# Delta's addition on GpSimd, a redrawn step, and the norm and router logits of twelve tiles inside the layer stack

## The chip, the cores and the metric

One core of a Trainium2 chip runs the whole program. Its engines work side by side, each through its own instruction list in order, and wait for one another by semaphores: TensorE (PE, matmuls into PSUM), VectorE (DVE), ScalarE (ACT), GpSimd (POOL, here from SBUF to SBUF), and SyncE (SP), which only issues DMAs. The metric is the device time of one launch in microseconds, the median of several runs.

## The reference, cut to what matters

The input is 32 sequences of 256 tokens with 128 features. Four Mamba layers, a residual and a norm, then a mixture of eight experts with one expert per token, and again a residual and a norm:

```python
for i in range(4):                                   # _mamba_layer
    u, z = split(x @ wi.T); u = silu(causal_conv(u, cw, cb))     # 256 channels
    dt, Bm, Cm = split(u @ wx.T)                     # 64, 16, 16
    delta = softplus(dt @ wdt.T + bdt)               # ln(1 + e^-|v|) + relu(v)
    h[t] = exp(delta * A) * h[t-1] + delta * u * Bm  # 16 states per channel
    y = (sum_n h * Cm + u * Dp) * silu(z)
    x = y @ wo.T
x = layernorm(x0 + x)
route = sigmoid(x @ Wr + br); e = argmax(route)
x = layernorm(x + max(route) * gelu(x @ W1[e]) @ W2[e])
```

All of it is float32, except that B is split exactly into three bfloat16 parts for its broadcast.

## The kernel before

**Tiles and steps.** The 8192 tokens are 16 tiles of 512 (two sequences each). A step is one layer of one tile; 64 steps follow each other in rounds of 16: four tiles (STREAMS) take turns, so a tile's next layer comes four steps later. Each engine but SP runs `run_steps`: steps 0 and 1 written out, a hardware loop of three turns of 16 steps, the last 14 steps written out.

**A step** has 16 slots, one for each state n. DVE makes dbu (`inputs`, L868: du times B of state n, which PE has broadcast into the one bank `ps_b`, L479), one state ahead, and scans over time (L879), which needs the decays exp(delta A) from ACT (`decay`, L720, two halves, two buffers). For the four states ON_POOL, POOL makes dbu instead (L1075), from a B that DMA has broadcast. POOL multiplies each scan's result by C (`weigh`, L1065). PE sums the 16 products and the skip term in PSUM (`sum_states`, L487, three slots late). After slot 3 DVE multiplies the finished sum of the previous step by silu(z) (`gate`, L851).

**The next step's inputs** are made in the same slots, at places given by constants. PE projects u with the convolution's taps (L416, `AT_U0`, `AT_U1`), z (L444), x (giving B, C and dt; L452), subtracts the parts of the split (L463) and projects delta (L472), all through the one bank `ps_j`, which ACT empties each time. ACT also does both Silus (L667, L672, with a table load ahead and one behind) and the softplus (L701, L702, L706, L710). DVE adds the softplus's two parts to delta (`make_delta`, L839, slot `AT_SUM`), POOL makes du (L1057, `AT_DU`). The order in a slot is that of the code. Rings of four (dbu, h_state, ch) and eight (C) limit how far engines drift apart.

**After a tile's last layer** PE projects it transposed (L406) and DVE adds it to `residual` in SBUF (L859), in four steps of each round. The input is loaded to `residual` by one DMA of 4 MB at the start, behind the weights; one of 4.7 MB zeroes `sorted_x`; SP loads the third and later x tiles behind both (L331).

**After the stack** DVE takes mean and variance of 64 blocks in two halves (L919, L924), POOL the power -1/2 (L1106), DVE centres and scales each tile (L937, L941), PE transposes it (L567), ACT copies, PE makes the logits (L574). Routing follows on DVE (from L948), POOL scatters the rows by expert (L1115), and 18 groups of four blocks go through their expert, gelu, second norm and scatter (L596 to L1133).

## Time and profile before

| | |
|---|---|
| median of 3 runs | 3862.51 us (3860.05 to 3863.45) |
| the profiled execution's own time | 3860.51 us |
| its span, first to last instruction | 3858.7 us |
| layer stack, first product to last gate | 98.94 to 3523.79 us |
| norm and logits, up to routing | 3527.88 to 3588.40 us |
| granted TensorE clock, mean | 0.971 |

The profile is one execution. "Busy" is the time between an instruction's start and its end; instructions in a row on one engine overlap a little, so the pace is read from start to start. "[0.69 <-ACT ps_decays L720]" behind a row says that the engine sat idle for 0.69 us before it, and what ended that.

### The profile page before, as it was taken

To read this page: it belongs to the slowest core of one execution; us is meant where nothing else is said; L and a number is where in the kernel's file an instruction comes from. 1 tells how busy PE (TensorE), PEld (TensorE's weight loads), DVE (VectorE), ACT (ScalarE), POOL (GpSimd) and SP (SyncE) were. 2 spreads that over 40 slices of the span, in tenths; PEclk is the share of its full clock that TensorE was granted. 3 is DMA by queue.
4 is the path that set the end of the run, shared out by engine and by line. 5 is a ranking of instruction groups with operands and counts; after the bars stand their busy time and mean duration, and the time that the engine had idled before them with its cause. 6 is when DMAs were issued, how large, how long until landed. Compare 5 with 4: busy or idle time off the path is not lost. (4 is left out here: it accounts for less than half of the span.)

```text
span 3858.7 us, 37088 instructions
## 1 busy us (share of the span) xinstructions
PE 3295.1 (85%) x8972; PEld 1454.8 (38%) x8972; DVE 3455.8 (90%) x2525; ACT 2333.2 (60%) x3512; POOL 3369.3 (87%) x1563
## 2 busy tenths in 40 slices
PE   2889989899898988999889998999988999886276
PEld 1333333333333333333333333333333333334276
DVE  0999999999999999999999999999999999998145
ACT  1666666666666666666666666666666666662044
POOL 0999999999999999999999999999999999995457
PEclk9999999999999999999999999999999999997588
DMA  7333333333333333333333333333333333332111
GB/s 192 94 94 103 102 103 102 93 104 106 105 102 93 102 103 103 103 93 107 105 103 102 91 103 103 102 104 93 103 102 100 102 94 99 103 100 71 33 53 54
DMA packets 223507, 378.24 MB, mean 98 GB/s; under 512 B 25222, under 2 KB 52233, under 8 KB 222896
## 3 DMA queue, kind: packets, MB, share of 16 engines
q1 hardware_dynamic: 218928, 367.25, 33.0%
q0 software_dynamic: 4352, 8.47, 0.7%
q8 instruction: 82, 1.34, 0.1%
q14 instruction: 145, 1.19, 0.1%
HBM read 358.17 MB, written 17.97 MB: 97 GB/s over the span
## 5 line engine op out<-in xcount | busy, mean ns | idle before, releaser
L1065 POOL TENSOR_TENSOR ch<-h_state,c_bcast 128x1024 f32<-128x1024 f32 x1024 | 2462.5, 2422 | 237.3 <-DVE h_state L879 234.4
L879 DVE TENSOR_TENSOR_SCAN h_state<-ps_decays,dbu 128x1024 f32<-128x1024 f32 x1024 | 2317.3, 2278 | 76.3 <-ACT ps_decays L720 76.3
L487 PE MATMUL ps_sum<-ch,ident_sb 128*128 128x512 f32 x4096 | 1920.3, 596 | 21.2 <-DVE gated L851 20.6
L720 ACT ACTIVATE ps_decays<-delta,a_sb 128x510 f32<-128x510 f32 x2048 | 1322.2, 679 | 934.7 <-DVE h_state L879 932.5
L487 PEld LDWEIGHTS ps_sum<-ch,ident_sb 128*128 128x128 f32 x4096 | 763.1, 190 | 848.7 <-issue 816.8
L868 DVE TENSOR_TENSOR dbu<-du,ps 128x1024 f32<-128x1024 f32 x768 | 922.3, 1201 | 31.5 <-PE ps L479 31.5
L1075 POOL TENSOR_TENSOR dbu<-du,b_bcast 128x1024 f32<-128x1024 f32 x256 | 602.8, 2355 | 0.1
L479 PE MATMUL ps<-bc_parts,sel_sb 96*128 96x512 bf16 x768 | 296.0, 385 | 274.7 <-DVE dbu L868 273.6
L416 PE MATMUL ps<-layer_in,w_tap_sb 128*128 128x512 f32 (+3 forms) x1024 | 483.4, 595 | 3.0 <-ACT sp_relu L702 1.4
L416 PEld LDWEIGHTS ps<-layer_in,w_tap_sb 128*128 128x128 f32 x1024 | 195.8, 191 | 251.0 <-issue 249.2
L479 PEld LDWEIGHTS ps<-bc_parts,sel_sb 96*128 96x128 bf16 x768 | 74.1, 97 | 568.6 <-DVE dbu L868 402.0
L1057 POOL TENSOR_TENSOR du<-delta,u 128x1024 f32<-128x1024 f32 x64 | 150.5, 2352 | 95.6 <-DVE delta L839 95.6
L656 ACT ACTIVATE sp_relu<-ps,chan_sb 128x512 f32<-128x512 f32 x128 | 87.9, 687 | 199.9 <-PE ps L416 199.8
L444 PE MATMUL ps<-layer_in,w_z_sb 128*128 128x512 f32 x256 | 139.5, 627 | 33.6 <-ACT sp_exp L662 32.4
L839 DVE TENSOR_TENSOR delta<-sp_relu,sp_exp 128x1024 f32<-128x1024 f32 x64 | 86.8, 1356 | 90.6 <-ACT sp_exp L710 90.6
L472 PE MATMUL ps<-dt_rows,w_delta_sb 64*128 64x512 f32 x256 | 145.5, 649 | 2.2 <-ACT sp_relu L702 1.4
L1115 POOL DMA_INDIRECT sorted_x<-residual,x_stage x64 | 62.3, 973 | 72.3 <-DVE residual L1004 53.1
L452 PE MATMUL ps<-u,w_x_sb 128*128 128x512 f32 x256 | 120.9, 594 | 3.0 <-ACT u L667 3.0
L494 PE MATMUL ps_sum<-u,skip_sb 128*128 128x512 f32 x256 | 120.3, 592 | 0.0
L662 ACT COPY sp_exp<-ps 128x512 f32<-128x512 f32 x128 | 74.3, 580 | 62.8 <-PE ps L444 62.8
L1013 DVE TENSOR_SCALAR du<-h_state 128x512 f32 x36 | 15.7, 437 | 100.5 <-PE ps_sum L617 91.9
L392 PE MATMUL ps<-gated,w_out_sb 128*128 128x512 f32 x192 | 95.2, 618 | 0.0
(115 smaller groups left out, 2047.4 us busy)
## 6 DMA issues: line engine op xcount, KB each, us to landing
c_bcast<-bc_hbm SPq DMA_DIRECT2D x1024, 256.0 KB, 3.3
b_bcast<-bc_hbm SPq DMA_DIRECT2D x256, 256.0 KB, 4.0
sorted_x<-zero_rows SPq DMA_DIRECT2D x1, 4680.0 KB, 44.6
c_bcast<-sorted_x SPq DMA_DIRECT2D x18, 260.0 KB, 2.8
x_stage<-in_x SPq DMA_DIRECT2D x16, 256.0 KB, 4.1
bc_hbm<-dt_rows SPq DMA_DIRECT2D x64, 64.0 KB, 3.1
h_state<-in_conv_w SPq DMA_DIRECT2D x1, 2048.0 KB, 8.4
h_state<-in_w SPq DMA_DIRECT2D x1, 2048.0 KB, 8.6
```

The lines of the kernel that those rows point to most:

```text
L416: last = pe.matmul(of_sequences(ps_j[:, :])[:, :, shift:SEQ], w_tap_sb[:, layer_of(k), D_CONV - 1 - shift, h * P:(h + 1) * P], of_sequence ...
L444: pe.matmul(ps_j[:, :], w_z_sb[:, layer_of(k), h * P:(h + 1) * P], layer_in[:, k % STREAMS, :], start=True, stop=True).then_inc(z_mm, 1)
L452: last = pe.matmul(ps_j[:, :], w_x_sb[:, layer_of(k), h, :], u[:, k % 2, h, :], start=(h == 0), stop=(h == HALVES - 1))
L472: pe.matmul(ps_j[:, :], w_delta_sb[DT_ROWS, layer_of(k), h * P:(h + 1) * P], dt_rows[DT_ROWS, :], start=True, stop=True).then_inc(delta_mm, 1)
L479: pe.matmul(ps_b[:, :], sel_sb[:, n, :], bc_parts[:, k % 2, :], start=True, stop=True).then_inc(b_ready, 1)
L487: last = pe.matmul(ps_y[h], ident_sb[:, :], ch[:, n % RING, h, :], start=(n == 0), stop=(n == D_STATE - 1))
L720: act.activation(ps_decays[:, n % 2, h * T:(h + 1) * T].rearrange("p (s t) -> p s t", s=SPT)[:, :, 1:SEQ], delta[:, k % 2, h, :].rearrange ...
L868: dve.tensor_tensor(dbu[:, n % RING, :].rearrange("p (h t) -> p h t", h=HALVES), du[:, k % 2], ps_b[:, :].unsqueeze(1).to_broadcast([P, HA ...
L879: dve.tensor_tensor_scan(h_state[:, n % RING, :], ps_decays[:, n % 2, :], dbu[:, n % RING, :], 0.0, ALU.mult, ALU.add).then_inc(scanned, 1)
L1057: pool.tensor_tensor(du[:, k % 2], delta[:, k % 2], u[:, k % 2], ALU.mult).then_inc(du_ready, 1)
L1065: pool.tensor_tensor(ch[:, n % RING], h_state[:, n % RING, :].rearrange("p (h t) -> p h t", h=HALVES), c_bcast[:, n % C_RING, :].unsqueeze ...
L1075: pool.tensor_tensor(dbu[:, n % RING, :].rearrange("p (h t) -> p h t", h=HALVES), du[:, k % 2], b_bcast[:, i, :].unsqueeze(1).to_broadcast ...
```

## The change

- **Delta** is added on POOL, after its weighing in slot 9, and no longer on DVE in slot 12.
- **The step is redrawn**: the places change; POOL makes dbu of states 2, 4, 8 and 12 instead of 2, 6, 9 and 12, four states ahead. State 2 is shared: DVE makes its first 128 channels, POOL the others, so PE broadcasts B for 13 states instead of 12. The first half of z goes through `z_raw`, the second straight from PSUM through Silu. The skip term is summed in slot 10. The second part of a u projection stands ahead of the sum in slot 15.
- **Norm and logits early**: for the 12 tiles of the first three rounds ACT computes sum, squares, power -1/2 (as exp(-ln/2)) and scaled rows in slots 12 to 15 of steps 2 to 5 of the next round. PE transposes them in slot 12 and makes the logits in slot 13 of steps 3 to 6, through `ps_j`; ACT copies the logits out in slot 14. In these steps the next u projection stands in slot 14 instead of 13 and waits for that copy. Four tiles are left for after the stack.
- **The start**: the first x tile and the first layer's weights are loaded first, and tile 0 starts on them. The load of `residual` is split in 16, two a step from step 1, the zeroes in nine parts from step 9.
- **Loops**: PE and ACT have all 64 steps written out; DVE and POOL the first 18 and the last 14, with a loop of two turns between.
- **The end**: the last group's second norm is put on POOL between the scatters of the group before.
- `a_exp`, `minus_sb` and `expert_of` now share memory with other buffers.

The diff, cut to its core:

```diff
-AT_U0 = (14, 15)
+AT_U0 = (13, 15)
 AT_U1 = (0, 1)
 AT_TAKE_U0, AT_TAKE_U1 = 0, 2
 AT_Z, AT_TAKE_Z = 2, 3
-AT_SILU = 4
-AT_X, AT_HIGH = 6, 6
+AT_SILU = 3
+AT_X, AT_HIGH = 5, 6
 LOADED_AHEAD = C_RING
-AT_REST, AT_MID, AT_REST2, AT_LOW = 7, 8, 8, 9
-AT_DELTA, AT_PARTS = 9, 10
-AT_EXP, AT_LN = 11, 12
-AT_SUM, AT_DU = 12, 12
+AT_REST, AT_MID, AT_REST2, AT_LOW = 6, 6, 7, 7
+AT_DELTA, AT_PARTS = (7, 9), 9
+AT_EXP, AT_LN = 10, 10
+AT_SUM, AT_DU = 9, 11
...
-ON_POOL = (2, 6, 9, 12)
-SKIP_AT = 4
-ON_DVE = tuple(n for n in range(D_STATE) if n not in ON_POOL)
-POOL_AHEAD = 3
+ON_POOL = (2, 4, 8, 12)
+SHARED = 2
+SKIP_AT = 10
+ON_DVE = tuple(n for n in range(D_STATE) if n not in ON_POOL or n == SHARED)
+POOL_AHEAD = 4
...
+AT_NORM, AT_XT, AT_LOGITS, AT_TAKE_LG = (12, 13, 14, 15), 13, 13, 14
+NORM_AT = range(2, 2 + STREAMS)
+LOGITS_AT = range(3, 3 + STREAMS)
...
+ZERO_PARTS, ZERO_FROM = 9, 9
+RESIDUAL_PER_STEP = 2
...
-            for s in range(2):
+            for s in range(2 + ROUND):
                 step(s, s)
-            with eng.Fori(0, steps // ROUND - 1) as j:
+            with eng.Fori(0, steps // ROUND - 2) as j:
                 for k in range(2, 2 + ROUND):
-                    step(j * ROUND + k, k)
+                    step(j * ROUND + (ROUND + k), k)
             for s in range(steps - ROUND + 2, steps):
                 step(s, s % ROUND)
...
+            sp.dma_start(x_stage[:, 0], x_t[0]).then_inc(x_loaded[0], 16)
+            for dst, src in ((ident_sb[:, :], ident), (w_u_sb[:, 0:1], w_u[:, 0:1]), (conv_place(0, 1), conv_rows(0, 1)),
+                             (chan_sb[:, :, :, :], chan)):
+                sp.dma_start(dst, src).then_inc(w_first, 16)
+            for dst, src in ((w_z_sb[:, :, :], w_z), (w_x_sb[:, :, :, :], w_x), (minus_sb, minus),
...
+                for t in range((s - 1) * RESIDUAL_PER_STEP, s * RESIDUAL_PER_STEP):
+                    if 0 <= t < tiles:
+                        load_residual(t)
+                if ZERO_FROM <= s < ZERO_FROM + ZERO_PARTS:
+                    zero_part(s - ZERO_FROM)
...
+            def transpose_early(s, t):
+
+                pe.wait_ge(in_ready, s + STREAMS)
+                pe.wait_ge(x1_early, t + 1)
+                for b in range(BLK):
+                    last = pe.transpose(ps_j[:, b * P:(b + 1) * P],
+                                        x1[:, t * BLK + b, :], ident_sb[:, :])
+                last.then_inc(xt_early, 1)
+
+            def logits_early(t):
+                pe.wait_ge(x1t_early, t + 1)
+                for b in range(BLK):
+                    last = pe.matmul(ps_j[:, b * EXPERTS:(b + 1) * EXPERTS], x1_t_early[:, b * P:(b + 1) * P], w_r_sb[:, :],
+                                     start=True, stop=True)
+                last.then_inc(lg_mm_early, 1)
...
+                    else:
+                        pe.wait_ge(in_ready, min(max(p + 2, STREAMS - 1), steps) if isinstance(p, int) else p + 2)
+                    if makes_logits(p - 2, k - 2):
+                        pe.wait_ge(lg_taken, tile_before(p - 2, k - 2, LOGITS_AT[0]) + 1)
+                    elif layer_of(k - 3) == LAYERS - 1 and not (isinstance(p, int) and p < 3):
...
+                    if n == AT_U0[1] and not is_last(s, 2):
+                        finish_u(s + 2, k + 2, 0)
...
                     if n == AT_OUT and layer_of(k - 1) == LAYERS - 1 and not is_step(s, 0):
                         project_out(s - 1)
-                    if not is_last(s, 2):
-                        if n == AT_U0[0]:
-                            project_u(s + 2, k + 2, 0)
-                        if n == AT_U0[1]:
-                            finish_u(s + 2, k + 2, 0)
...
+                    if n == AT_OUT and makes_logits(s, k):
+                        transpose_early(s, tile_before(s, k, LOGITS_AT[0]))
+                    if n == AT_LOGITS and makes_logits(s, k):
+                        logits_early(tile_before(s, k, LOGITS_AT[0]))
+                    if n == AT_U0[0] + makes_logits(s, k) and not is_last(s, 2):
+                        project_u(s + 2, k + 2, 0)
+
+            pe.wait_ge(w_first, 16 * FIRST_DMAS)
+            project_in(0, 0)
...
-            def take_z(p, h):
-                if h == 0:
-                    wait(act, delta_ready, p)
-                act.wait_ge(z_mm, 2 * p + h + 1)
-                act.copy(z_raw[:, h, :], ps_j[:, :]).then_inc(z_taken, 1)
+            def take_z(p):
+                wait(act, delta_ready, p)
+                act.wait_ge(z_mm, 2 * p + 1)
+                act.copy(z_raw[:, :], ps_j[:, :]).then_inc(z_taken, 1)
 
...
-                act.wait_ge(z_taken, 2 * p + 2)
-                act.activation(z_gate[:, k % 2], z_raw[:, :, :], ACT.Silu).then_inc(z_ready, 1)
+                act.wait_ge(z_mm, 2 * p + 2)
+                act.activation(z_gate[:, k % 2, 1, :], ps_j[:, :], ACT.Silu).then_inc(z_taken, 1)
+                act.wait_ge(z_taken, 2 * p + 1)
+                act.activation(z_gate[:, k % 2, 0, :], z_raw[:, :], ACT.Silu).then_inc(z_ready, 1)
...
+            def norm_early(t, part):
+
+                if part == 0:
+                    act.wait_ge(res_done, t + 1)
+                    act.wait_ge(eps_set, 1)
+                    for b in range(BLK):
+                        last = act.activation(unread[:, b, :], row_of_tile(t, b), ACT.Identity, scale=-1.0 / D_MODEL,
+                                              accum_out=minus_mean[:, b:b + 1])
+                    last.then_inc(early_s, 1)
+                if part == 1:
+                    act.wait_ge(early_s, t * 5 + 1)
+                    for b in range(BLK):
+                        last = act.activation(unread[:, b, :], row_of_tile(t, b), ACT.Square, bias=minus_mean[:, b:b + 1],
+                                              accum_out=square_sum[:, b:b + 1])
+                    last.then_inc(early_s, 1)
+                if part == 2:
+                    act.wait_ge(early_s, t * 5 + 2)
+                    act.activation(rstd, square_sum, ACT.Ln, scale=1.0 / D_MODEL, bias=eps_sb[:, 0:1]).then_inc(early_s, 1)
+                    act.wait_ge(early_s, t * 5 + 3)
+                    act.activation(rstd, rstd, ACT.Exp, scale=-0.5).then_inc(early_s, 1)
+                    act.wait_ge(early_s, t * 5 + 4)
+                    for b in range(BLK):
+                        last = act.activation(shift[:, b:b + 1], minus_mean[:, b:b + 1], ACT.Identity, scale=rstd[:, b:b + 1])
+                    last.then_inc(early_s, 1)
+                if part == 3:
+                    act.wait_ge(early_s, t * 5 + 5)
+                    for b in range(BLK):
+                        last = act.activation(row_of_tile(t, b), row_of_tile(t, b), ACT.Identity, scale=rstd[:, b:b + 1],
+                                              bias=shift[:, b:b + 1])
+                    last.then_inc(x1_early, 1)
+
+            def take_xt_early(t):
+                act.wait_ge(xt_early, t + 1)
+                act.copy(x1_t_early, ps_j[:, :]).then_inc(x1t_early, 1)
+
+            def take_lg_early(t):
+                act.wait_ge(lg_mm_early, t + 1)
+                act.copy(lg_early[:, t * BLK * EXPERTS:(t + 1) * BLK * EXPERTS], ps_j[:, 0:BLK * EXPERTS]).then_inc(lg_taken, 1)
...
+                if makes_logits(s, k):
+                    dve.wait_ge(lg_mm_early, tile_before(s, k, LOGITS_AT[0]) + 1)
+                if norms(s, k):
+                    dve.wait_ge(x1_early, tile_before(s, k, NORM_AT[0]) + 1)
...
+                mine = 1 if n == SHARED else HALVES
+                dve.tensor_tensor(dbu[:, n % RING, 0:mine * T].rearrange("p (h t) -> p h t", h=mine), du[:, k % 2, 0:mine],
+                                  ps_b[:, :].unsqueeze(1).to_broadcast([P, mine, T]), ALU.mult).then_inc(dbu_ready, 1)
...
-                    if n == AT_SUM and not is_last(s):
-                        make_delta(s + 1, k + 1)
...
+            dve.wait_ge(lg_taken, early_tiles)
+            dve.tensor_tensor(blocks_of(lg)[:, of_early], blocks_of(lg_early[:, :]),
+                              b_r_sb[:, :].unsqueeze(1).to_broadcast([P, early_tiles * BLK, EXPERTS]), ALU.add)
+            dve.wait_ge(lg_mm, STREAMS)
+            dve.tensor_tensor(blocks_of(lg)[:, of_late], blocks_of(ps_lg[:, :])[:, of_late],
+                              b_r_sb[:, :].unsqueeze(1).to_broadcast([P, STREAMS * BLK, EXPERTS]), ALU.add).then_inc(routed, 1)
...
+            def make_delta(p, k):
+                pool.wait_ge(sp_ln, p + 1)
+                pool.tensor_tensor(delta[:, k % 2], sp_relu[:, :, :], sp_exp[:, :, :], ALU.add).then_inc(delta_ready, 1)
...
+                    if n == AT_SUM and not is_last(s):
+                        make_delta(s + 1, k + 1)
...
+            for g in range(groups - 1):
                 rstd2(g)
                 if g >= BEHIND:
                     scatter_out(g - BEHIND)
-            for g in range(groups - BEHIND, groups):
-                scatter_out(g)
+            scatter_out(groups - 3)
+            scatter_out(groups - 2, range(2))
+            rstd2(groups - 1)
+            scatter_out(groups - 2, range(2, GROUP))
+            scatter_out(groups - 1)
```

## Rows read from the trace of the kernel before

**Rows 1.** The page, busy us (share) xinstructions, whole span.

```profile
PE 3295.1 (85%) x8972; PEld 1454.8 (38%) x8972; DVE 3455.8 (90%) x2525; ACT 2333.2 (60%) x3512; POOL 3369.3 (87%) x1563
```

**Rows 2.** Windows from gate to gate: us; busy of PE, PEld, DVE, ACT, POOL; PEclk; DMA.

```profile
1821.98:1875.88 53.90, 49.05 (x131) 21.04 (x131) 51.99 (x32) 34.98 (x52) 49.87 (x21) 1.00 0.37 104
3106.14:3159.62 53.48, 48.15 (x115) 19.43 (x115) 51.41 (x32) 34.98 (x52) 49.80 (x21) 1.00 0.35 100
```

**Rows 3.** Timeline of DVE, one step: start, us, what, [idle before <- releaser].

```profile
1821.98 1.20 DVE L851 TENSOR_TENSOR gated<-ps_sum,z_gate 128x1024 f32<-128x1024 f32 x1
1823.10 1.21 DVE L868 TENSOR_TENSOR dbu<-du,ps 128x1024 f32<-128x1024 f32 x1
1824.23 4.46 DVE L879 TENSOR_TENSOR_SCAN h_state<-ps_decays,dbu 128x1024 f32<-128x1024 f32 x2
1828.61 1.20 DVE L868 TENSOR_TENSOR dbu<-du,ps 128x1024 f32<-128x1024 f32 x1
...
1833.81 2.29 DVE L879 TENSOR_TENSOR_SCAN h_state<-ps_decays,dbu 128x1024 f32<-128x1024 f32 x1 [0.69 <-ACT ps_decays L720]
...
1851.31 1.36 DVE L839 TENSOR_TENSOR delta<-sp_relu,sp_exp 128x1024 f32<-128x1024 f32 x1 [0.31 <-ACT sp_exp L710]
...
1855.92 0.66 DVE L859 TENSOR_TENSOR residual<-ps,residual 128x512 f32 x1
```

**Rows 4.** Groups by line, whole span: busy us, mean ns, idle before.

```profile
L1065 POOL TENSOR_TENSOR ch<-h_state,c_bcast 128x1024 f32<-128x1024 f32 x1024 | 2462.5, 2422 | 237.3 <-DVE h_state L879 234.4 <-PE ps_sum L487 1.0
L879 DVE TENSOR_TENSOR_SCAN h_state<-ps_decays,dbu 128x1024 f32<-128x1024 f32 x1024 | 2317.3, 2278 | 76.3 <-ACT ps_decays L720 76.3
...
L868 DVE TENSOR_TENSOR dbu<-du,ps 128x1024 f32<-128x1024 f32 x768 | 922.3, 1201 | 31.5 <-PE ps L479 31.5
```

**Rows 5.** Timeline of POOL in the same step, and du's group by line.

```profile
1814.03 6.99 POOL L1065 TENSOR_TENSOR ch<-h_state,c_bcast 128x1024 f32<-128x1024 f32 x3
...
1846.89 7.99 POOL L1065 TENSOR_TENSOR ch<-h_state,c_bcast 128x1024 f32<-128x1024 f32 x3
...
L1057 POOL TENSOR_TENSOR du<-delta,u 128x1024 f32<-128x1024 f32 x64 | 150.5, 2352 | 95.6 <-DVE delta L839 95.6
```

**Rows 6.** Timeline of PE, a sum, and the broadcast two groups later.

```profile
1703.37 1.88 PE L487 MATMUL ps_sum<-ch,ident_sb 128*128 128x512 f32 x4
...
1706.80 0.38 PE L479 MATMUL ps<-bc_parts,sel_sb 96*128 96x512 bf16 x1
```

**Rows 7.** Timeline of ACT in that step, and a group by line.

```profile
1845.54 1.30 ACT L720 ACTIVATE ps_decays<-delta,a_sb 128x510 f32<-128x510 f32 x2 [0.72 <-DVE h_state L879]
...
1849.02 1.28 ACT L720 ACTIVATE ps_decays<-delta,a_sb 128x510 f32<-128x510 f32 x2
...
L814 ACT ACTIVATE z_gate<-delta,x_stage 128x128 f32<-128x128 f32 x40 | 18.9, 487 | 6.7 <-POOL x_stage L1128 6.7
```

**Rows 8.** Timeline after the stack, and two groups by line.

```profile
3527.88 6.27 DVE L919 BATCH_NORM_STATS2 z_gate<-residual 128x6 f32<-128x128 f32 x32
...
3548.25 1.11 PE L567 MATMUL ps_decays<-ident_sb,residual 128*128 128x128 f32 x4 [21.13 <-DVE residual L941]
...
3588.40 0.69 DVE L948 TENSOR_TENSOR du<-ps,b_r_sb 128x512 f32<-128x512 f32 x1 [18.64 <-PE ps L574]
...
L1106 POOL TENSOR_TENSOR z_gate<-z_gate 128x32 f32<-128x32 f32 x2 | 10.9, 5454 | 0.2
...
L937 DVE TENSOR_TENSOR residual<-residual,z_gate x16 | 11.0, 686 | 0.2 <-issue 0.2
```

**Rows 9.** Timeline of the stretch before the stack, all engines.

```profile
22.12 1.65 DVE L906 TENSOR_SCALAR skip_sb<-ident_sb,chan_sb 128x128 f32<-128x128 f32 x8
...
59.53 1.09 PE L388 MATMUL ps<-ident_sb,x_stage 128*128 128x128 f32 x4 [38.22 <-DMA x_stage<-in_x]
...
61.38 6.22 PE L416 MATMUL ps<-layer_in,w_tap_sb 128*128 128x512 f32 x8 [0.77 <-ACT layer_in L648]
...
98.94 1.22 DVE L868 TENSOR_TENSOR dbu<-du,ps 128x1024 f32<-128x1024 f32 x1 [2.98 <-PE ps L479]
```

More of the change, by code:

```diff
@@ L173, in layer_stack_moe @@
         x1_prob = residual[:, :, D_MODEL:D_MODEL + 1]
+        a_exp = gated[:, 0, 0:LAYERS * HALVES * D_STATE]
+        x1_t_early = gated[:, 0, :]
+        unread = gated[:, 1, :].rearrange("p (b d) -> p b d", b=BLK)
+        minus_mean, square_sum, rstd, shift = [norm[:, i, :] for i in range(4)]
         x1_id = residual[:, :, D_MODEL + 1:ROW].bitcast(I32)
@@ L290, in tile_of, with norms, makes_logits, tile_before @@
             return round_of(s, k) * STREAMS + k % STREAMS
+        def norms(s, k):
+            return k % ROUND in NORM_AT and not (isinstance(s, int) and s < ROUND)
+        def makes_logits(s, k):
+            return k % ROUND in LOGITS_AT and not (isinstance(s, int) and s < ROUND)
+        def tile_before(s, k, first):
+            rounds_before = (s - ROUND) // ROUND if isinstance(s, int) else (s - (ROUND + k)) // ROUND + k // ROUND
+            return rounds_before * STREAMS + (k % ROUND - first)
         block = ctx.enter_context(nc.Block())
@@ L353, in _ @@
                 load_c(0, 0, n)
+            for t in range(3, STREAMS + 1):
+                load_x(t, t - 2)
             for s in range(steps):
@@ L554, in _ @@
                 project_delta(0, 0, h)
+            for p in range(1, STREAMS - 1):
+                project_in(p, p)
             project_u(1, 1, 0)
             finish_u(1, 1, 0)
-            run_steps(pe, step)
+            for s in range(steps):
+                step(s, s)
             for n in range(D_STATE - LAG, D_STATE):
@@ L579, in _ @@
             transpose_x1(0, 0)
-            for t in range(1, tiles):
+            for t in range(1, STREAMS):
                 transpose_x1(t, t % 2)
                 logits(t - 1, 1 - t % 2)
-            logits(tiles - 1, 1)
+            logits(STREAMS - 1, 1)
             pe.wait_ge(order_loaded, 16)
@@ L779, in _ @@
             softplus_ln(0)
+            act.wait_ge(w_loaded, 16 * WEIGHT_DMAS)
+            act.activation(a_exp[:, :], a_sb[:, :], ACT.Exp).then_inc(a_neg, 1)
+            act.wait_ge(a_neg, 1)
+            act.mul(a_sb[:, :], a_exp[:, :], -1.0).then_inc(a_ready, 1)
+            for p in range(1, STREAMS - 1):
+                take_in(p, p)
             act.wait_ge(a_ready, 1)
             act.wait_ge(zeroed, 2)
-            run_steps(act, step)
+            for s in range(steps):
+                step(s, s)
             def take_x1_t(t, i):
@@ L788, in take_x1_t @@
                 act.copy(x1_t[i], ps_t[i]).then_inc(xt_ready, 1)
-            take_x1_t(0, 0)
-            take_x1_t(1, 1)
-            with act.Fori(1, tiles // 2) as j:
-                for i in range(2):
-                    take_x1_t(j * 2 + i, i)
+            for t in range(STREAMS):
+                take_x1_t(t, t % 2)
             act.wait_ge(routed, MAX_FOUND)
@@ L856, in add_residual @@
                 dve.wait_ge(out_mm, t + 1)
[L857 removed]
+                dve.wait_ge(residual_loaded, 16 * tiles)
                 rows = residual[:, bass.ds(t * BLK, BLK), 0:D_MODEL]
@@ L946, in _ @@
[L946 to L949 removed]
+            dve.wait_ge(rstd_s, 1)
+            for t in range(early_tiles, tiles):
+                tile_rows = residual[:, t * BLK:(t + 1) * BLK, 0:D_MODEL]
+                dve.tensor_tensor(tile_rows, tile_rows, ln_mv[:, t * BLK:(t + 1) * BLK, 0:1].to_broadcast([P, BLK, D_MODEL]),
+                                  ALU.subtract).then_inc(centred, 1)
+                dve.wait_ge(centred, t - early_tiles + 1)
+                dve.tensor_tensor(tile_rows, tile_rows,
+                                  ln_rstd[:, t * BLK:(t + 1) * BLK].unsqueeze(2).to_broadcast([P, BLK, D_MODEL]),
+                                  ALU.mult).then_inc(x1_ready, 1)
@@ L1136, in scatter_out @@
                         ).then_inc(out_scattered[g % GROUP_BUFS], 16)
-            for g in range(groups):
+            for g in range(groups - 1):
                 rstd2(g)
```

171 lines of the change are left out of this document (84 added, 87 removed).

## Prediction

> **What bounds the kernel now.** Four views were read: the page's busy shares, the granted clock and busy time of single steps, the groups by line, and then DVE's, POOL's, PE's and ACT's timelines over one step of the layer stack, and the stretches before and after the stack.
>
> The page shows four engines loaded at once: DVE 90%, POOL 87%, PE 85% [rows 1]. The stack is 64 steps (16 tiles x 4 layers), and the distance from one step's gate (L851) to the next is its period: 53.90 us in a step with a residual addition, 53.48 us near the end; in these windows DVE works 52.0 and 51.4 us, POOL 49.9 and 49.8, PE 49.1 and 48.2, ACT 35.0, at a granted clock of 1.00 [rows 2]. So DVE sets the pace, POOL and PE run 4 to 5 us behind it, and ACT is a third idle.
>
> What DVE does in a step, by start-to-start times (busy intervals overlap by 0.08): two scans and their pair in 4.38, so 2.19 a scan; 1.12 for the gate, 1.13 for a product dbu [rows 3]. With 16 scans, 12 products (1.115), the gate and the delta addition (1.36 busy, so 1.28) this is 35.1 + 13.4 + 1.1 + 1.3 = 50.9; a residual addition adds 0.58 [rows 3]. 53.90 - 50.9 - 0.6 = 2.4 us are waits. The groups say which: the scan has 76.3 us of idle before it, all put down to ACT's decays, the product 31.5 us put down to PE's B broadcast [rows 4], and each delta addition waits 0.31 for ACT's logarithm [rows 3]. Over 64 steps that is 1.2 + 0.5 + 0.3 = 2.0 a step; the rest is the restart after a wait, which loses the 0.08 overlap.
>
> POOL waits 234.4 us for scans, 3.7 a step [rows 4]: it isn't the bound. But three of its products take 6.99 us in one place and 7.99 us where DVE's delta addition (1851.31) falls into them [rows 5]: that addition, which reads two SBUF tensors, holds POOL up by 1.0 us.
>
> **The step, part by part.** *Delta to POOL* removes from DVE 1.28 and the wait of 0.31 + 0.08. On POOL it is an elementwise operation of du's form and size, 2.35 busy [rows 5], 2.32 start to start. What stands behind it on POOL is two weighings, du and everything after; du feeds DVE's first product of the next step.
>
> *State 2 shared* gives DVE half a product. No row shows half a product; the nearest is the residual addition, 512 columns, PSUM and SBUF, 0.66 busy, 0.58 start to start [rows 3]. Bounds: 0.52 (half of the pure 1.115, less nothing for its start) to 1.115. I take 0.60. POOL is relieved of 1.16, PE gets one more broadcast (0.38 [rows 6]).
>
> *POOL's sum*: 16 weighings, 3 whole B products, du, delta = 21 operations x 2.32 (6.99 for three, last one unshortened) + 1.2 = 49.9 us, and the 1.0 of hold-up is gone.
>
> *DVE's sum without waits*: 35.1 + 13.4 + 0.6 + 1.1 = 50.2. That is 3.1 under 53.3. Whether the waits go hangs on the redrawn order; I walked one step through with DVE at no-wait pace (slot n: product n+1, scan n; slots of 3.3 us, 2.2 where POOL makes the product).
> - ACT: two table loads and both Silus stood in slot 4, now in slot 3, where DVE has the gate (1.12) as well; decay 5 is made before them. Decay 6 ends about 1.1 us before scan 6 wants it. The tightest later ones are decay 12, behind the parts, exponential and logarithm now all in slots 9 and 10, with 0.7 spare, and decay 8 with 0.8. The 1.2 us of ACT waits go.
> - PE: four groups of four recorded matmuls (two pairs in 3.43 [rows 6], 1.72 a group) stand between broadcasts 1 of the next step and 3: 0.38 + 4 x 1.72 + 2 x 0.38 = 8.0 at most, where DVE takes 2.2 + 1.1 + 2.2 + 0.6 + 2.2 = 8.3 for what lies between the products. The old order left DVE 7.6 there, and it waited. Margins are 0.3 to 0.6 us in three places. PE's whole work is some 46.5 us in 50.2.
> - The logarithm: from a decay's start (1845.54) over parts and exponential to 1849.02 is 3.48, the logarithm 1.04 busy [rows 7]: it is ready 4.6 us after scan 9. POOL comes to delta 4.3 after scan 9 if it has fallen behind by its usual 1 to 2 us. So POOL waits there 0 to 0.4 in each step, which its spare of 50.2 - 49.9 just covers. du is then ready 1.4 us before DVE asks.
>
> I take the whole 3.02 us (2.4 waits + 1.28 delta - 0.60, less 0.06 for restarts) for 62 steps: -187 us. For waits that the walk misses I add 0.1 a step, +6.
>
> **Early norm and logits.** Twelve tiles, in 15 of the 64 steps. ACT gets 18 small operations and 2 copies a tile, in slots 12 to 15, where it has 14 us less 7 of work. No row shows an activation with an accumulated sum; the nearest, 128x128 with pointer scale and bias, is 0.487 busy [rows 7], 0.4 in a row. At 0.4 to 0.8 each, a slot's four take 1.6 to 3.2; at the upper end decays 15 and 0 come about 1 us late each. PE gets four transposes, eight short matmuls and, dearest, a wait: the next tile's projection stands a slot later, behind the logits and ACT's copy of them, since all use one bank. PE then does 1.72 x 4 behind slot 14 with no spare; walked through, DVE's products 1, 2 and 3 of the next step lose 0.3, 0.2 and 0.8. I take 1.3 us for each of 12 tiles, +16, between 0 and 36 (3.0 each, if norm and logits both delay).
>
> *After the stack*: from the last residual to the routing's first operation is 3588.40 - 3527.88 = 60.5 us [rows 8]: 64 blocks of statistics (6.27 for 32), two powers of 5.45, then 16 tiles through PE in 3588.40 - 3548.25 = 40.2, 2.5 each [rows 8]. With 16 blocks: 3.1 + 1.1 statistics, 3.3 for addition and power on POOL (5.45 scaled to half its columns, plus 0.5), 1.5 centring and scaling of the first tile (two operations of 0.69 [rows 8]), three more at 1.43, then transpose, copy, logits 3.4: 17.1. Gain 43.4. Bounds 39 (the power doesn't shrink) to 45.
>
> *Before the stack*: PE's third transpose waits 38.22 us for an x tile, whose DMA stands behind the residual's and the zero rows', and only then does the chain of tile 0 begin at 61.38 [rows 9]. Now tile 0 goes first and that traffic is spread over steps 1 to 17. PE still waits for the skip matrices (22.12 + 1.65 [rows 9], ready 1.5 earlier with less to multiply): start at about 22.3, 39.1 earlier, and 1.2 less with one z copy gone. Given back: delta on POOL +1.1, two tiles' transposes and copies behind the softplus, before the second tile's projection (eight such matmuls take 6.22 at this point of the trace [rows 9]) and the first broadcast: the first product, at 98.94 before [rows 9], comes at 64. Gain 35, between 25 and 39.
>
> *The end*: a scatter that need not wait for the last ACT piece: 0.4.
>
> *Unrolling*: PE and ACT now run 64 steps written out, DVE and POOL 32. The written-out steps of before take 53.48, the looped ones 53.90 - 0.58 = 53.32 [rows 2]: written out is 0.16 slower, for 46 more steps up to +7 if it applied without the margins; I take 0 here and keep it in the range. The Trainium skill (Runtime: NRT & Kernel Launch, Instruction fetch mechanics) says fetch ahead in straight code is mostly hidden and that unrolled code is to be preferred; the rows above don't agree. By its rule alone the sum would be 0 or a little below.
>
> **Sum.** The profiled execution took 3860.5 us (span 3858.7, the rest lies around it), 2.0 under the median 3862.5. 3860.5 - 187 + 6 + 16 - 43.4 - 35 - 0.4 = 3616.7; with the 2.0, 3618.7. I say 3617 us, 6.4% less.
>
> **Rivals.**
> *A. New waits take the removed ones' place.* Margins of 0.3 to 0.8 us on PE and ACT are as small as what I neglect. If about 1 us of waits a step comes back: 3617 + 62 = 3680. For it: the old order, fitted to the old work, still waited in four places per step. Against: every slot walked through has a margin.
> *B. POOL becomes the bound.* Its 49.9 is within 1% of DVE's 50.2, and it has a new wait in the middle. If the logarithm comes 1.5 us later than reckoned, the POOL loop is 51.4: +1.2 x 62 = 74, 3690. For: PE must deliver the delta projections in slots 7 and 9 behind everything else. Against: three-deep rings (scan 13 needs weighing 9, done 5 us earlier).
> *C. Slower than before.* One mechanism: POOL stands still at the delta addition until ACT's logarithm. It costs the difference between the logarithm's arrival and POOL's, once a step, and eats the front-and-tail gain of 78 us plus 187: from 4.4 us of standing still a step the kernel is slower; at 5 us, 49.9 + 5 = 54.9 a step: 3617 + 62 x 4.7 = 3908. The logarithm would have to come 9 us after scan 9 instead of 4.6.
> *D. The prologue doesn't shorten*, since the weights' arrival was held up by the same traffic shape: 3617 + 30 = 3647.
>
> **Chances.** Forecast 60% (own range 3595 to 3640), A 18%, B 10%, D 8%, C 2%, better than forecast's range 2%. The time lies in 3592 to 3682 with 8 in 10. A measurement of this kernel tells 0.2% (8 us) from no change: faster 0.97, within 0.01, slower 0.02.
>
> **What will show it.** Gate to gate at 50.2 to 50.5 us; no idle before scans from ACT in most steps; POOL's three weighings never above 7.0 us in the stack; POOL's idle before delta under 0.5; half products of 0.6 to 0.7 busy. First product near 64 us; last residual to routing 17 us. Wrong would be a period above 51 us, ACT more than 1 us late with decays in the norm steps, or idle on DVE before product 3 in every step.

## The result, and the profile after

The changed kernel takes 3590.66 us, the median of 4 runs (3589.25 to 3591.74), against 3862.98 us for the kernel before, the median of 4 (3860.05 to 3864.61): a ratio of 0.9296, 95% interval 0.928 to 0.9312, so 7.0% less. The forecast of 3617 us is 26 us too high, and the measured time lies 1.3 us below the low end of its range. The profiled execution took 3591.74 us, its span is 3589.8.

Line 1 of the page of the kernel after, against [rows 1]:

```profile
PE 3251.8 (91%) x9036; PEld 1460.1 (41%) x9036; DVE 3353.8 (93%) x2410; ACT 2362.8 (66%) x3836; POOL 3365.8 (94%) x1625
```

Two windows from gate to gate of the kernel after: a step that also makes norm and logits, and a plain one. The columns are those of [rows 2].

```profile
1087.43:1137.68 50.25, 48.90 (x129) 21.23 (x127) 50.25 (x31) 40.22 (x80) 49.90 (x23) 1.00 0.35 106
2194.78:2245.00 50.22, 47.82 (x117) 19.77 (x115) 50.22 (x32) 34.44 (x52) 49.89 (x23) 1.00 0.36 106
```

DVE is busy for the whole window: no wait is left on it. POOL has 0.3 us to spare. The norm and the logits put 5.8 us on ACT and 1.1 on PE, and lengthen the step by 0.03.

The groups by line, which answer to [rows 4 and 5]:

```profile
L1196 POOL TENSOR_TENSOR ch<-h_state,c_bcast 128x1024 f32<-128x1024 f32 x1024 | 2389.3, 2363 | 14.6 <-DVE h_state L1002 10.4
L1002 DVE TENSOR_TENSOR_SCAN h_state<-ps_decays,dbu 128x1024 f32<-128x1024 f32 x1024 | 2314.9, 2276 | 0.4 <-ACT ps_decays L795 0.4
...
L991 DVE TENSOR_TENSOR dbu<-du,ps 128x1024 f32<-128x1024 f32 (+1 forms) x832 | 960.2, 1154 | 42.3 <-PE ps L547 42.3
...
L1183 POOL TENSOR_TENSOR delta<-sp_relu,sp_exp 128x1024 f32<-128x1024 f32 x64 | 151.2, 2363 | 85.1 <-ACT sp_exp L785 85.1
```

The scan's wait for decays fell from 76.3 us to 0.4. The product's 42.3 is 39.77 before the very first product (the prologue) and 2.5 in all others together, where it was 28.5 (31.5 less the first product's 2.98 [rows 9]). POOL's wait for scans fell from 234.4 to 10.4. Delta's 85.1 is 56.87 for tile 0's, before the first step; in the steps POOL waits 0.3 to 0.4 for ACT's logarithm, and 0.6 to 0.9 in the 13 steps that follow one with a residual addition.

POOL's and DVE's timelines in a plain step of the kernel after:

```profile
2216.82 2.35 POOL L1196 TENSOR_TENSOR ch<-h_state,c_bcast 128x1024 f32<-128x1024 f32 x1
2219.50 2.36 POOL L1183 TENSOR_TENSOR delta<-sp_relu,sp_exp 128x1024 f32<-128x1024 f32 x1 [0.33 <-ACT sp_exp L785]
...
2228.75 7.00 POOL L1196 TENSOR_TENSOR ch<-h_state,c_bcast 128x1024 f32<-128x1024 f32 x3
2235.69 1.28 POOL L1207 TENSOR_TENSOR dbu<-du,b_bcast 128x512 f32<-128x512 f32 x1
```

```profile
2236.72 0.66 DVE L991 TENSOR_TENSOR dbu<-du,ps 128x512 f32<-128x512 f32 x1
2237.30 2.28 DVE L1002 TENSOR_TENSOR_SCAN h_state<-ps_decays,dbu 128x1024 f32<-128x1024 f32 x1
```

Delta is 2.36 busy on POOL, three weighings are 7.0 (no single one in the stack takes more than 2.43, where before some took 3.37), and half a product is 0.58 from start to start on DVE and 1.22 on POOL.

**Where the 269 us come from.** The distance of the gates was read for all 64 steps in both traces.

| stretch | before | after | difference |
|---|---|---|---|
| start to the first gate | 165.13 | 130.91 | -34.2 |
| 49 periods, to the 50th gate | 2620.15 | 2467.95 | -152.2 |
| 13 periods, to the 63rd | 696.06 | 654.13 | -41.9 |
| the last period | 42.45 | 43.52 | +1.1 |
| last gate to the end | 334.9 | 293.3 | -41.6 |
| span | 3858.7 | 3589.8 | -268.9 |

The step gives 194.1 us: 3.11 in each of the first 49 periods and 3.22 in the 13 after them, where a plain step of before was 0.17 longer (53.48 against 53.30 to 53.31). A plain step is 53.30 before and 50.22 after, 3.08 less; three periods of before, each the first of a round, stand out with 53.40 to 54.16.

### The profile page after: what moved, and what is told of

Same layout as the page of the kernel before. It is cut to its first block and busy times, and to the rows that moved or that the text cites. A ratio compares the mean times of both kernels' runs of the same rounds, so it can differ in the third digit from the quotient of the medians.

```text
span 3589.8 us, 34219 instructions
## 1 busy us (share of the span) xinstructions
PE 3251.8 (91%) x9036; PEld 1460.1 (41%) x9036; DVE 3353.8 (93%) x2410; ACT 2362.8 (66%) x3836; POOL 3365.8 (94%) x1625
## 5 line engine op out<-in xcount | busy, mean ns | idle before, releaser
L1196 POOL TENSOR_TENSOR ch<-h_state,c_bcast 128x1024 f32<-128x1024 f32 x1024 | 2389.3, 2363 | 14.6 <-DVE h_state L1002 10.4
L555 PEld LDWEIGHTS ps_sum<-ch,ident_sb 128*128 128x128 f32 x4096 | 772.1, 190 | 815.4 <-issue 761.3
L991 DVE TENSOR_TENSOR dbu<-du,ps 128x1024 f32<-128x1024 f32 (+1 forms) x832 | 960.2, 1154 | 42.3 <-PE ps L547 42.3
L1207 POOL TENSOR_TENSOR dbu<-du,b_bcast 128x1024 f32<-128x1024 f32 (+1 forms) x256 | 535.3, 2091 | 0.1
L547 PE MATMUL ps<-bc_parts,sel_sb 96*128 96x512 bf16 x832 | 319.6, 384 | 74.2 <-DVE dbu L991 73.2
L1183 POOL TENSOR_TENSOR delta<-sp_relu,sp_exp 128x1024 f32<-128x1024 f32 x64 | 151.2, 2363 | 85.1 <-ACT sp_exp L785 85.1
L670 PE MATMUL ps_decays<-ident_sb,c_bcast 128*128 128x128 f32 x72 | 11.3, 282 | 93.0 <-DMA c_bcast<-sorted_x 93.0
L776 ACT ACTIVATE sp_exp<-ps,chan_sb 128x512 f32<-128x512 f32 x128 | 86.7, 678 | 6.1 <-PE ps L540 4.4
```

What stands on the lines that cost most here:

```text
L547: pe.matmul(ps_b[:, :], sel_sb[:, n, :], bc_parts[:, k % 2, :], start=True, stop=True).then_inc(b_ready, 1)
L555: last = pe.matmul(ps_y[h], ident_sb[:, :], ch[:, n % RING, h, :], start=(n == 0), stop=(n == D_STATE - 1))
L991: dve.tensor_tensor(dbu[:, n % RING, 0:mine * T].rearrange("p (h t) -> p h t", h=mine), du[:, k % 2, 0:mine], ps_b[:, :].unsqueeze(1).to_b ...
L1183: pool.tensor_tensor(delta[:, k % 2], sp_relu[:, :, :], sp_exp[:, :, :], ALU.add).then_inc(delta_ready, 1)
L1196: pool.tensor_tensor(ch[:, n % RING], h_state[:, n % RING, :].rearrange("p (h t) -> p h t", h=HALVES), c_bcast[:, n % C_RING, :].unsqueeze ...
L1207: pool.tensor_tensor(dbu[:, n % RING, first * T:].rearrange("p (h t) -> p h t", h=HALVES - first), du[:, k % 2, first:], b_bcast[:, i, :]. ...
```

## The experiments

Each ran beside the kernel before on the same chip. On the two chips used for all but e7 the kernel before took 3867 us at the median (on that of e7 3866), so by its ratio the changed kernel would take 3594 to 3595 there. It didn't itself run beside them: a comparison with it goes by two ratios, each with an interval of about 0.0015 on either side, and so is good to about 8 us. The distances of the gates in the traces are much finer.

**e1: norm and logits all after the stack.** Everything else is as in the changed kernel.

```diff
-        early_tiles = tiles - STREAMS
+        early_tiles = 0
...
-            for t in range(1, STREAMS):
+            for t in range(1, tiles):
```

> The norm and logits of all 16 tiles stand behind the stack again; all else is the changed kernel. Theory N (the early part costs the stack nothing, since its steps last 50.22 to 50.25 us like the others): only the stretch from the last residual addition to routing grows back, from 19.9 us to 60.5, or some 4 more, since the statistics stand in one part instead of two: 3590.7 + 41 to 45 = 3632 to 3636, and the gates stay 50.22 apart. Rival (my forecast's 1.3 us a tile, hidden somewhere that the gates' distance does not show): the stack gives back 16 us, 3616 to 3620.

Measured: 3643.18 us, ratio 0.9422 (0.9406 to 0.9438), so 49 us over the changed kernel. The gates stand 50.22 apart in all plain steps. From the last gate to the end it takes 344.5 us, 51 more than the changed kernel and 10 more than the kernel before. The expectation had 41 to 45. Some 9 of the 10 are in the wait of DVE's first centring for POOL's power:

```profile
3317.08 10.58 POOL L1237 TENSOR_TENSOR z_gate<-z_gate 128x64 f32<-128x64 f32 x1
```

```profile
3327.70 0.69 DVE L1060 TENSOR_TENSOR residual<-residual,z_gate 128x512 f32<-128x512 f32 x1 [9.57 <-POOL z_gate L1237]
```

The kernel before took the power in two halves [rows 8], the first beside DVE's statistics; this form takes all 64 columns in one. So part of the 51 us belongs to my edit. What follows for the change: without its early part the stack is no shorter (2468.0 us from the first to the 50th gate in both). The early part costs the stack nothing.

**e2: the norm's parts made longer.** A table load, 1.28 us on ACT, ahead of the first and the second part.

```diff
             def norm_early(t, part):
+                if part in (0, 1):
+                    act.preload_act_table_set("natural_log_exp_and_others")
```

> A table load of the set that is active anyway (1.28 us each) stands ahead of ACT's two accumulating parts of the early norm, so that these parts take about 2.5 and 2.8 us, what the forecast had supposed (2.4 each) instead of the 1.2 and 1.6 of the trace. Theory N1 (the forecast's walk was right, only its price of an accumulating activation was too high): ACT's logits copy comes about 1.5 us after PE wants to go on, DVE loses 1 to 2 us in each step with both norm and logits (9 of them): +9 to +18 us, 3600 to 3609, with idle on DVE before products and scans in those steps. Rival N2 (PE's order has room that the walk did not see): under 3 us, 3590 to 3594.

Measured: 3615.06 us, ratio 0.9349 (0.9333 to 0.9365), 20 us over the changed kernel, 2 more than the upper end that was expected. The nine steps with norm and logits take 52.76 us instead of 50.25, the three with the norm alone 50.8 to 50.9 instead of 50.22 to 50.24, those with logits alone 50.25; in all the stack is 24.6 us longer. ACT's copy of the logits, PE's next u projection, and DVE in this order:

```profile
1127.38 0.18 ACT L840 COPY lg_early<-ps 128x32 f32<-128x32 f32 x1
```

```profile
1127.70 1.95 PE L479 MATMUL ps<-layer_in,w_tap_sb 128*128 128x512 f32 x4 [1.35 <-ACT lg_early L840]
```

```profile
1127.47 2.29 DVE L1003 TENSOR_TENSOR_SCAN h_state<-ps_decays,dbu 128x1024 f32<-128x1024 f32 x1 [1.00 <-ACT ps_decays L795]
1129.99 1.22 DVE L992 TENSOR_TENSOR dbu<-du,ps 128x1024 f32<-128x1024 f32 x1 [0.23 <-PE ps L547]
1133.63 0.69 DVE L992 TENSOR_TENSOR dbu<-du,ps 128x512 f32<-128x512 f32 x1 [0.22 <-PE ps L547]
1137.19 1.22 DVE L992 TENSOR_TENSOR dbu<-du,ps 128x1024 f32<-128x1024 f32 x1 [0.67 <-PE ps L547]
```

The projection waits 1.35 for the copy, and products 1, 2 and 3 lose 0.23, 0.22 and 0.67 us: the prediction had walked out 0.3, 0.2 and 0.8. This mechanism exists as described. The 1.00 before the scan is another one, a late decay, which the prediction had only at the upper end of its range. Neither condition, a late copy or a late decay, is met in the change.

**e3: the logarithm one slot later.**

```diff
-AT_EXP, AT_LN = 10, 10
+AT_EXP, AT_LN = 10, 11
```

> The softplus's logarithm stands one slot later on ACT, behind a pair of decays (1.24 us). Rival B of the forecast (POOL waits for it once a step, and what it waits adds to its 49.9 us): POOL's loop becomes 51.1 to 51.4, +0.9 to +1.2 a step, 3645 to 3665. Theory P (the logarithm's time hangs on DVE's scan 9, so POOL only falls 1.2 us further behind DVE, once and for all, and takes it out of the rings; DVE asks for du 1.4 us after it is ready): no change, 3588 to 3594, POOL's idle before delta still about 0.3 us.

Measured: 3594.82 us, ratio 0.9295 (0.9279 to 0.931): no difference. The gates of plain steps stand 50.22 to 50.36 apart, with two of 50.60. The group of POOL's delta in this kernel:

```profile
L1183 POOL TENSOR_TENSOR delta<-sp_relu,sp_exp 128x1024 f32<-128x1024 f32 x64 | 150.8, 2356 | 93.3 <-ACT sp_exp L785 93.3
```

POOL's delta starts 25.8 us behind a gate, 24.7 in the changed kernel (2219.50 - 2194.78); yet in plain steps POOL waits hardly longer for it, some 0.36 against 0.33. It runs 1.1 us further behind DVE, once, and stays there. Rival B, as the prediction priced it, charged such a shift in each step; its own 1.5 us is more than this run's 1.1.

**e4: state 2 not shared but all on POOL.**

```diff
-SHARED = 2
+SHARED = None
```

> State 2 is not shared: POOL makes the whole product, DVE none of it. DVE's own work falls to 50.22 - 0.58 = 49.64 us a step, POOL's is 22 operations x 2.32 = 51.0. Theory P (the slower of the two sets the step, without any addition for their waits on each other): steps of 51.0 to 51.1 us, +0.8 to +0.9 in 63 steps, 3641 to 3648, DVE idle before scans or products put down to POOL, POOL without idle. Rival (POOL still has reserve, its pitch is under 2.32, or the shared state costs more than it brings): 3555 to 3595.

Measured: 3622.94 us, ratio 0.9369 (0.9353 to 0.9384), 28 us over the changed kernel. The window of a plain step, and DVE's wait in it:

```profile
2215.67:2266.59 50.92, 47.87 (x115) 19.59 (x114) 49.74 (x31) 34.37 (x52) 50.92 (x23) 1.00 0.35 105
```

```profile
2252.26 1.22 DVE L991 TENSOR_TENSOR dbu<-du,ps 128x1024 f32<-128x1024 f32 x1 [1.18 <-POOL du L1188]
```

Here POOL is the bound: 22 operations of 2.314 are 50.9, and DVE waits 1.0 to 1.2 us for du in a plain step and 0.6 in one with a residual addition. My expectation of 3641 to 3648 was too high for two reasons: a plain step grows by 0.68 (50.22 to 50.90), not 0.8 to 0.9, and the steps with a residual addition are no longer than the others now, since DVE's 0.58 falls into its wait. This is what rival B describes, with its price: POOL as the bound costs the work in its loop, in every step.

**e5: delta's addition back on DVE**, after scan 11, in the new order.

```diff
-AT_SUM, AT_DU = 9, 11
+AT_SUM, AT_DU = 11, 11
...
+                    if n == AT_SUM and not is_last(s):
+                        make_delta(s + 1, k + 1)      # dve
```

> The changed kernel with delta's addition back on DVE, behind scan 11, all other places kept. Theory D (DVE's own work sets the step; delta costs it 1.28 us start to start, and a DVE operation on two SBUF tensors holds POOL up by 1.0): steps of 51.5 us, up to 51.9 if DVE waits for the logarithm there, +80 to +105 us: 3670 to 3700; three weighings that fall on the addition take 8.0 us again instead of 7.0, and POOL has 2 to 3 us of idle a step. Rival R (the redrawn order alone made the gain, and DVE has room for delta): under +20, 3590 to 3611.

Measured: 3702.22 us, ratio 0.9573 (0.9557 to 0.9589), 108 us over the changed kernel. DVE's addition, and POOL around it:

```profile
2034.84 1.90 DVE L961 TENSOR_TENSOR delta<-sp_relu,sp_exp 128x1024 f32<-128x1024 f32 x1
```

```profile
2018.77 6.96 POOL L1199 TENSOR_TENSOR ch<-h_state,c_bcast 128x1024 f32<-128x1024 f32 x3
2026.34 2.35 POOL L1199 TENSOR_TENSOR ch<-h_state,c_bcast 128x1024 f32<-128x1024 f32 x1 [0.61 <-DVE h_state L1006]
2028.65 2.36 POOL L1210 TENSOR_TENSOR dbu<-du,b_bcast 128x1024 f32<-128x1024 f32 x1
2030.97 7.98 POOL L1199 TENSOR_TENSOR ch<-h_state,c_bcast 128x1024 f32<-128x1024 f32 x3
```

The period of plain steps is 52.01 to 52.05 between the 18th and the 50th gate, 50.22 + 1.81: the addition takes 1.90 us there, not the 1.36 of [rows 3], and 1.81 from start to start. Before and behind that stretch, where DVE and POOL run written-out code, the addition takes 1.74 and the period is 51.88 to 51.91:

```profile
2713.68 1.74 DVE L961 TENSOR_TENSOR delta<-sp_relu,sp_exp 128x1024 f32<-128x1024 f32 x1
```

No DVE wait is left in the steps, for the logarithm or anything else. The addition costs both engines more than its 1.36: three of POOL's weighings take 7.98 instead of 6.96, and the addition itself 0.54 more than before. That it would be longer wasn't expected (80 to 105 us for the 108).

**e6: only delta's addition moved**, in the kernel before.

```diff
                     if n == AT_SUM and not is_last(s):
-                        make_delta(s + 1, k + 1)      # dve
+                        make_delta(s + 1, k + 1)      # gpsimd, ahead of make_du
```

> The kernel before with one part of the change: delta's addition on POOL, in slot 12 ahead of du. Theory D: DVE loses the 1.28 and the wait for the logarithm, 1.67 us a step; POOL's 22 operations x 2.314 = 50.9 stay under the remaining 51.6: -104 us, 3763 on a chip where the kernel before takes 3867; DVE's waits for ACT's decays (0.7 and 0.5) and PE's broadcasts stay as they were. Rival R (waits for delta and du take its place, since POOL reaches both later): a loss of what DVE then idles before its first product, 3830 or more.

Measured: 3811.75 us, ratio 0.9857 (0.9841 to 0.9874), 55 us under the kernel before, between the two theories. The period is 52.63, 0.67 less than before. Groups of DVE:

```profile
L875 DVE TENSOR_TENSOR_SCAN h_state<-ps_decays,dbu 128x1024 f32<-128x1024 f32 x1024 | 2318.8, 2280 | 75.9 <-ACT ps_decays L720 75.9
...
L864 DVE TENSOR_TENSOR dbu<-du,ps 128x1024 f32<-128x1024 f32 x768 | 922.9, 1202 | 159.6 <-POOL du L1054 145.0
```

```profile
2048.63 1.22 DVE L864 TENSOR_TENSOR dbu<-du,ps 128x1024 f32<-128x1024 f32 x1 [1.26 <-POOL du L1054]
```

The waits for decays stay (75.9, as in [rows 4]), and a new one of 1.24 to 1.27 us a plain step comes in: du is one operation later on POOL, in its old place. Removing the addition took 1.28 and its wait of 0.39 from DVE, and the wait for du gave most of it back. A residual addition's 0.58 is hidden in it in nearly all such steps, as in e4 (their period is 52.63 too; the two that stand out, 53.2 and 53.0, are the ones right behind a round's four).

**e7: PE's and ACT's 64 steps written out**, in the kernel before.

```diff
-            run_steps(pe, step)
+            for s in range(steps):
+                step(s, s)
```

> The kernel before, with the 64 steps of PE and of ACT written out and nothing else changed. Theory F (what the prediction took): nothing, 3862 to 3868 us on a chip where the kernel before takes 3865. Theory G (the rows of before: looped steps of 53.32 us against written-out ones of 53.48, so 0.16 for each of the 46 looped steps): +7 us, about 3872. Theory H (each turn of the loop costs PE and ACT something that a written-out step doesn't): 0.1 to 0.3 us a step less, 3852 to 3861. The distance of the gates in the steps that were looped tells them apart: 53.32, 53.48 or under 53.25.

Measured: 3866.66 us against 3865.82, ratio 1.0 (0.9991 to 1.0009). Two windows, of a step that was in the loop and one that wasn't:

```profile
2464.95:2518.32 53.37, 48.15 (x115) 19.43 (x115) 51.39 (x32) 34.99 (x52) 49.81 (x21) 1.00 0.35 100
3161.84:3215.33 53.49, 48.15 (x115) 19.42 (x115) 51.41 (x31) 35.00 (x52) 49.79 (x21) 1.00 0.33 100
```

Nothing, as the prediction took it. The formerly looped steps went from 53.30 to 53.37, 0.07 longer, which over 46 steps is 3 us and within the interval. The rest of the 0.17 isn't in PE's or ACT's loop; DVE and POOL still change from loop to written-out code at that place. In the changed kernel both kinds take 50.22.

**e8: a later wait for the skip matrices.** PE waits for them ahead of tile 1's u instead of tile 0's.

```diff
             pe.wait_ge(taps_ready, D_CONV)
-            pe.wait_ge(skip_made, 1)
             for h in range(HALVES):
                 project_u(0, 0, h)
...
+            pe.wait_ge(skip_made, 1)
             project_u(1, 1, 0)
```

> The changed kernel, but PE waits for the skip matrices only before it enters the steps, not ahead of tile 0's u projection, so that u runs while the remaining weights arrive (they are there at 21.4 us in the profile; u began at 26.6). Theory: z can start at about 22 us instead of 37.5: -14 to -16 us, 3579 to 3581 where the changed kernel takes 3595. Rival: the chain behind hangs on something else that arrives at 21 to 26 us (DVE's tap products, the x tile of the second stream), and less than 6 us come.

Measured: 3575.85 us, ratio 0.9248 (0.9233 to 0.9264), 18 us under the changed kernel. Both halves of tile 0's u projection on PE, and DVE's first product, in the changed kernel and then in e8:

```profile
26.64 5.54 PE L479 MATMUL ps<-layer_in,w_tap_sb 128*128 128x512 f32 x8 [17.80 <-DVE skip_sb L1032]
...
32.96 3.68 PE L479 MATMUL ps<-layer_in,w_tap_sb 128*128 128x512 f32 x8 [0.78 <-ACT sp_relu L730]
...
66.31 1.22 DVE L991 TENSOR_TENSOR dbu<-du,ps 128x1024 f32<-128x1024 f32 x1 [39.77 <-PE ps L547]
```

```profile
11.02 6.26 PE L479 MATMUL ps<-layer_in,w_tap_sb 128*128 128x512 f32 x8 [2.11 <-ACT layer_in L722]
...
18.06 3.68 PE L479 MATMUL ps<-layer_in,w_tap_sb 128*128 128x512 f32 x8 [0.78 <-ACT sp_relu L730]
...
51.76 1.22 DVE L991 TENSOR_TENSOR dbu<-du,ps 128x1024 f32<-128x1024 f32 x1 [26.53 <-PE ps L547]
```

The projection and the first product are both some 15 us earlier, as expected; the first gate comes at 114.15 instead of 130.91, 16.8 earlier, so of the 18 us between the two ratios about 17 are in the trace up to there.

**e9: e8, and state 2 shared by columns.** DVE takes 192 of each half's 512 columns, POOL 320.

```diff
-                mine = 1 if n == SHARED else HALVES
+                mine = MINE if n == SHARED else T        # MINE = 192
```

> As e8, and state 2 is shared unevenly, by columns: DVE makes 192 of 512 columns of both halves, POOL 320. By the slopes between the whole and the half product (DVE 1.115 and 0.58, POOL 2.31 and 1.22 start to start) both engines then need 50.09 us a step. Theory (the slower of the two sets the step, with no loss when they are equal): -0.13 in 63 steps beyond e8, -8 us: 3571 to 3573. Rival (equal loads make them wait on each other in turn): as slow as e8 or slower, 3580 to 3590.

Measured: 3569.22 us (3568.06 to 3570.53), ratio 0.923 (0.9215 to 0.9246), 6.6 us under e8, which ran beside it, and the fastest of all; 8 were expected. Its plain step:

```profile
2225.10:2275.19 50.09, 47.82 (x117) 19.77 (x115) 50.09 (x31) 34.36 (x52) 50.09 (x23) 1.00 0.41 106
```

DVE and POOL are both busy for all of it: their two sums meet here, so by them another cut of state 2 would give nothing (none was run). The steps with norm and logits stay at 50.25, so the 0.13 comes in 50 steps and not in 63: 6.5 us.

## Why the prediction missed, step by step

**Right: what bounds the kernel, and that the waits go.** DVE's sum without waits was worked out as 50.2; the period is 50.22. The signs named for the step hold: no ACT wait before scans in the steps, three weighings at 7.0, half products of 0.66, and delta's wait under 0.5 in all but the 13 steps behind one with a residual addition, where it is 0.6 to 0.9 and costs DVE nothing.

**The step itself, mis-sized by 7 us.** Forecast 3.02 x 62 = 187, measured 194.1. A plain step gives 3.08 (53.30 to 50.22), 4 us more in 62 steps: I had taken off 0.06 for restarts, of which none is left, and 0.60 for half a product, where 0.58 was the row's own number [rows 3]. The three long periods of before, 53.40 to 54.16, add 1, and the last 13 steps, which were 0.17 longer before, add 2.

**Wrong: "for waits that the walk misses I add 0.1 a step, +6".** From its second product on DVE waits 2.9 us for products and scans in the whole stack, 0.6 of it behind the first gate. The walk's margins of 0.3 to 0.8 held.

**Wrong: "I take 1.3 us for each of 12 tiles, +16".** This is the step that took the forecast out. The change pays 0.02 to 0.03 in such a step. The failing term is the price of an activation that also sums, "0.4 to 0.8" with no row for it. ACT's timeline of the kernel after:

```profile
1118.77 0.58 ACT L835 COPY gated<-ps 128x512 f32<-128x512 f32 x1
1119.25 0.40 ACT L814 ACTIVATE gated<-residual,norm 128x128 f32<-128x128 f32 x1
1119.55 0.19 ACT L814 ACTIVATION_READ_ACCUMULATOR gated<-residual,norm 128x1 f32 x1
1119.64 0.39 ACT L814 ACTIVATE gated<-residual,norm 128x128 f32<-128x128 f32 x1
...
1122.02 0.18 ACT L839 COPY lg_early<-ps 128x32 f32<-128x32 f32 x1
```

It is an activation and a read of the accumulator, 0.39 us for the pair from start to start (0.295 in the first part, L808), so the two parts take 1.55 and 1.18 us, where 1.6 to 3.2 each, in the middle 2.4, stood in the walk. The logits' copy at 1122.02 is therefore there before PE wants the bank: PE's u projection follows on its sum without a gap.

```profile
1121.03 1.88 PE L555 MATMUL ps_sum<-ch,ident_sb 128*128 128x512 f32 x4
1122.74 1.88 PE L479 MATMUL ps<-layer_in,w_tap_sb 128*128 128x512 f32 x4
```

e2 is the counter-test: it gives ACT back 1.28 us in each part, so 2.46 and 2.83, and a step of 52.76 comes out, 2.5 us longer, of which the three products' waits with their restarts are about 1.4 and the late decay 1.1. So the 1.3 had its cause right, and what was wrong is that ACT would be late at all. Where between the two prices the loss sets in, and whether it grows from there gradually, wasn't run.

In sum, the three terms 16, 6 and 7 make 29 us of too high a forecast, and the prologue, the last period and the stretch after the stack give 4 back: 25 us, by the profiled executions (3616.7 forecast, 3591.74 measured). The low end of 3592 lies 25 below the forecast; it had room for the free norm (16) and 9 more, and needed a little over that.

**The prologue, nearly right.** Forecast -35, by the first product; that comes 32.6 earlier (98.94 to 66.31), the first gate 34.2. The start of tile 0 was reckoned at about 22.3, "for the skip matrices (22.12 + 1.65, ready 1.5 earlier)"; it came at 26.64, because the loads that DVE's last tap products wait for landed 3.8 us later than before (these products start at 21.41, before at 17.57), and the skip matrices are made behind them. What followed was shorter than I had reckoned, and the first product stands at 66.3 for 64. e8 shows that this wait was worth some 17 us: the prediction named it and didn't ask whether tile 0 needs it.

**After the stack, nearly right.** Forecast: 17.1 us from the last residual to the routing (the terms as they stand there add up to 16.7), measured 19.9, from these rows:

```profile
3300.61 3.19 DVE L1043 BATCH_NORM_STATS2 z_gate<-residual 128x6 f32<-128x128 f32 x16
...
3305.44 2.93 POOL L1240 TENSOR_TENSOR z_gate<-z_gate 128x16 f32<-128x16 f32 x1
...
3320.49 0.29 DVE L1075 TENSOR_TENSOR du<-ps,b_r_sb 128x128 f32<-128x128 f32 x1 [6.20 <-PE ps L648]
```

The power shrank with its columns as assumed (16 of 32, 2.93 of 5.45). The tiles went through PE at a pace of 2.45 and not the 1.43 that DVE alone would allow: PE's matmuls in [rows 8] had already shown 2.5 a tile. In all -41.6 for -43.8 with the end's 0.4.

**Rivals.** A: no new waits came. B: POOL's sum was right at 49.9, so 0.3 us from being the bound, and e4 shows it as the bound, at 50.9 a step and 28 us in all; but the cause that B named, a late logarithm, costs nothing at 1.1 us (e3); its 1.5 wasn't run. C rested on the same cause at a larger size, which wasn't run either. D: the last weights' arrival did come later, by 3.8 us, not by 30.

**Unrolling at 0: right**, by e7 for PE and ACT; the rows' +7 isn't there. The 16 more steps that DVE and POOL have written out weren't run alone; in the changed kernel plain steps take 50.22 in their loop and outside it. The Trainium skill's rule (Runtime: NRT & Kernel Launch, Instruction fetch mechanics) that fetch ahead in straight code is mostly hidden agrees with the ratio of 1.0 in e7; the gain that its preference for unrolled code would suggest isn't seen.

**The parts and the whole.** All but the addition's move (e5: the order, with state 2 shared) takes the period of plain steps from 53.30 to 52.03, the move alone (e6) to 52.63, both together to 50.22: 3.08, where the two alone add up to 1.94. In the old order the move brings in a wait of 1.24 for du, which the new order doesn't have; in the new order the addition left on DVE takes 1.81 from start to start instead of 1.28, so that moving it is worth 1.81. How much of the order's part is the shared half product (0.58 of DVE's work) and how much the waits, no run splits. What isn't settled either is where the 0.17 of the last 13 steps of before comes from: written-out code on DVE and POOL isn't slower as such, for in e5 and e6 the plain steps at that place are 0.15 and 0.10 shorter than the looped ones (51.88 against 52.03, 52.53 against 52.63).

## What to carry to other kernels

Where a small piece of work is put into the gaps of an idle engine, find the moment at which its result is wanted and the moment at which it is there: if the order of these two is unsure, forecast two cases with their chances and not a price between them. A fixed lateness that the buffers carry needn't cost anything in each step (1.1 us in e3), while work in the loop of an engine near the bound is paid in each (0.68 us a step in e4), so add up each engine's loop first. And look at each wait ahead of the first tile and ask whether this tile needs it: e8's moved line is worth some 17 us.
